# Sums over channels and over probability tiles moved from TensorE and GpSimd to VectorE

## What was changed

VectorE adds the four channel tiles of the second normalisation (`x2`, then its centred squares) into one tile, and TensorE multiplies that one tile. The spread of the head scale uses 32 of the 128 rows for each tile of channels. In groups 0 to 2 VectorE adds probability tiles 6 and 7 into `late`, and TensorE sums `late` and `acc` at the end of the group. In group 3 VectorE adds tiles 0 to 5 into `acc`, GpSimd adds none, and tiles 6 and 7 go to TensorE. The key chunks are split anew between the steps, and the first two output products come two steps later.

```diff
@@ -186,8 +186,10 @@
 LAG = 2
 N_STEP = G * KT
 
-N_ACC = [6, 6, 6, 5]
+N_ACC = [6, 6, 6, 1]
 ACC_BEFORE = [sum(N_ACC[:g]) - g for g in range(G + 1)]
+BY_DVE = [(7,), (7,), (7,), (1, 2, 3, 4, 5)]
+DVE_BEFORE = [sum(len(k) for k in BY_DVE[:g]) for g in range(G + 1)]
 N_PLACED = 16 * (3 * GH + 1)
 
 
@@ -199,7 +201,7 @@
 N_FIRST = NS + 6
 N_KEYS = G * HALF
 
-K_FILL = [2, 6, 8, 12, 16, 24]
+K_FILL = [2, 5, 7, 10, 13, 16, 24]
 
 
 
@@ -212,7 +214,7 @@
 
 
 TURN_BEHIND = {NS + 1: 0} | {(g + 1) * NS: g for g in range(1, G - 1)}
-OUT_AT = {KT * (G - 1) + PAIRED * g: g for g in range(G - 2)}
+OUT_AT = {KT * (G - 1) + PAIRED * (g + 1): g for g in range(G - 2)}
 COPY_AT = 2 * PAIRED
 
 
@@ -313,6 +315,7 @@
     hr = at("hr", pH + 1024, [P, OWN])
     rstd2 = at("rstd2", pH + 1024, [P, OWN])
     xc2 = at("xc2", pM + 1032, [P, ET, OWN])
+    sum2 = at("sum2", pH, [P, OWN])
     xn2 = at("xn2", pM + 10256, [P, ET, OWN])
     sx2 = at("sx2", pM, [P, ET, Q])
     xk = at("xk", pV + 1032 * 4, [P, ET, Q])
@@ -327,6 +330,7 @@
               enumerate((pV, pM + 6160, pA + 4096, places["c"]))]
     q_rows = at("q_rows", pS, [NR, G, GH, Q], F32R)
     pt = [at(f"pt{i}", p, [P, GH, Q]) for i, p in enumerate((pM + 4096, pS + 2 * SLOT, pS + 2 * SLOT + 1024, pS + 3 * SLOT))]
+    late = at("late", places["maa1"], [P, GH, Q])
     acc = [at(f"acc{i}", pM + 2048 + 1024 * i, [P, GH, Q]) for i in range(2)]
     o = at("o", pS + 4 * SLOT, [P, G, 2 * Q])
     maskf = at("maskf", places["maa1"], [1, S2], F32R)
@@ -382,6 +386,7 @@
     hmean_filled, hcentred, hvar_filled = (sem(n) for n in ("hmean_filled", "hcentred", "hvar_filled"))
     hrstd_filled = sem("hrstd_filled")
     haffine, gated, wo_filled, x2_ready = sem("haffine"), sem("gated"), sem("wo_filled"), sem("x2_ready")
+    x2_summed = sem("x2_summed")
     xk_ready, xr_ready = sem("xk_ready"), sem("xr_ready")
     fk_filled, relu_ready, kk_ready, fr_filled = (sem(n) for n in ("fk_filled", "relu_ready", "kk_ready", "fr_filled"))
     rr_ready, fv_filled, mixed_out, x3_ready = (sem(n) for n in ("rr_ready", "fv_filled", "mixed_out", "x3_ready"))
@@ -393,6 +398,7 @@
     scores_filled, scores_read, max_turned = (sem(n) for n in ("scores_filled", "scores_read", "max_turned"))
     max_taken, scored, exp_done = (sem(n) for n in ("max_taken", "scored", "exp_done"))
     max_placed = [sem(f"max_placed{g}") for g in range(G)]
+    late_added = sem("late_added")
     pv_done, added, summed, sum_inverted = sem("pv_done"), sem("added"), sem("summed"), sem("sum_inverted")
     o_read, o_normed, out_filled = sem("o_read"), sem("o_normed"), sem("out_filled")
     out_done, out_stored = sem("out_done"), sem("out_stored")
@@ -919,8 +925,10 @@
 
                     act.wait_ge(pv_done, step - NPT + 1)
                     g0, kt0 = (step - NPT) // KT, (step - NPT) % KT
-                    if kt0 < N_ACC[g0]:
+                    if kt0 < N_ACC[g0] and N_ACC[g0] > 1:
                         act.wait_ge(added, ACC_BEFORE[g0] + max(kt0, 1))
+                    else:
+                        act.wait_ge(late_added, DVE_BEFORE[g0] + (1 if g0 < G - 1 else BY_DVE[g0].index(max(kt0, 1)) + 1))
                 e = EXP + 2 * (step % 2)
                 act.activation(pt[step % NPT][:].rearrange("p (e j) q -> p e (j q)", e=2), bank[:, e:e + 2, :], ACT.Exp,
                                scale=SCALE).then_inc(exp_done, 1)
@@ -1127,15 +1135,26 @@
             dve.wait_ge(haffine, m + 1)
             dve.wait_ge(gate_ready, m + 1)
             dve.tensor_tensor(att[:, m, :], att[:, m, :], g_sb[:, m, :], ALU.mult).then_inc(gated, 1)
+        def add_tiles(of, m, made, before):
+
+            dve.wait_ge(made, before + m + 1)
+            if m >= 2:
+                dve.wait_ge(x2_summed, (ET - 1 if of is hsq else 0) + m - 1)
+            dve.tensor_tensor(sum2[:], of[:, 0, :] if m == 1 else sum2[:], of[:, m, :], ALU.add).then_inc(x2_summed, 1)
+
         dve.wait_ge(x_own_loaded, 32)
         for m in range(ET):
             dve.wait_ge(wo_filled, m + 1)
             dve.tensor_tensor(x2[:, m, :], x2[:, m, :], bank[:, m, 0:OWN], ALU.add).then_inc(x2_ready, 1)
+            if m >= 1:
+                add_tiles(x2, m, x2_ready, 0)
         dve.tensor_scalar(maskf[:], mask8[:], 1.0, -MASKED, ALU.subtract, ALU.mult).then_inc(mask_made, 1)
         dve.wait_ge(mean_filled, 1)
         dve.wait_ge(x2_ready, ET)
         for m in range(ET):
             dve.tensor_tensor(xc2[:, m, :], x2[:, m, :], bank[:, MEAN2, 0:OWN], ALU.subtract).then_inc(centred, 1)
+        for m in range(1, ET):
+            add_tiles(hsq, m, squared, ET)
         key_parts(1, 0)
         dve.wait_ge(rstd_ready, SECOND_LN)
         for m in range(ET):
@@ -1205,8 +1224,25 @@
             dve.wait_ge(sum_inverted, g + 1)
             dve.tensor_tensor(o[:, g, 0:Q], o[:, g, 0:Q], rsum[:, g % 2, :], ALU.mult).then_inc(o_normed, 1)
 
+        def add_late(g, kt):
+
+            step = g * KT + kt
+            if g < G - 1:
+                dve.wait_ge(*((summed, g) if g >= 1 else (key_placed[G - 1], N_PLACED)))
+            elif kt == 1:
+                dve.wait_ge(summed, g - 1)
+            else:
+                dve.wait_ge(late_added, DVE_BEFORE[g] + kt - 1)
+            dve.wait_ge(exp_done, step + 1)
+            to = late if g < G - 1 else acc[g % 2]
+            before = acc[g % 2] if g == G - 1 and kt > 1 else pt[(step - 1) % NPT]
+            dve.tensor_tensor(to[:], before[:], pt[step % NPT][:], ALU.add).then_inc(late_added, 1)
+
+        late_behind = {N_FIRST + AHEAD * KT * (g + 1) - 1: g for g in range(G - 2)}
         query_low_part(0)
         for tile in range(N_SCORE):
+            if tile - 1 in late_behind:
+                add_late(late_behind[tile - 1], KT - 1)
             if tile in TURN_BEHIND:
                 take_maxima(TURN_BEHIND[tile])
             maximum(tile)
@@ -1218,9 +1254,17 @@
             if made in LAST_KEYS and LAST_KEYS[made] % ET == ET - 1:
                 key_parts(G - 1, LAST_KEYS[made] // ET - (G - 1) * HALF)
         take_maxima(G - 1)
-        for g in range(G - 1):
-            invert_sum(g)
-            normalise(g)
+        invert_sum(0)
+        normalise(0)
+        add_late(G - 2, KT - 1)
+        invert_sum(1)
+        normalise(1)
+        for kt in (1, 2, 3):
+            add_late(G - 1, kt)
+        invert_sum(G - 2)
+        add_late(G - 1, 4)
+        normalise(G - 2)
+        add_late(G - 1, 5)
 
         dve.wait_ge(summed, G)
         dve.wait_ge(o_normed, G - 2)
@@ -1544,21 +1588,19 @@
         key_fill(K_FILL[2])
         pe.wait_ge(rstd_ready, HEAD_LN)
         for m in range(ET):
-            rows(bank[:, m, 0:OWN], [(con[:, C_HBC + m * P:C_HBC + (m + 1) * P], hr[:])]).then_inc(hrstd_filled, 1)
+            q = slice(QUAD * m, QUAD * (m + 1))
+            rows(bank[:, m, 0:OWN], [(con[q, C_HBC + m * P:C_HBC + (m + 1) * P], hr[q, :])]).then_inc(hrstd_filled, 1)
         key_fill(K_FILL[3])
         pe.wait_ge(*weight_loaded("Wo"))
         pe.wait_ge(scaled, ET)
         by_input(lambda m: bank[:, m, 0:OWN], W["Wo"], lambda t: att[:, t, :], gated, wo_filled)
-        for t in range(ET):
-            pe.wait_ge(x2_ready, t + 1)
-            ins = pe.matmul(bank[:, MEAN2, 0:OWN], mean_w[:], x2[:, t, :], start=(t == 0), stop=(t == ET - 1))
-        ins.then_inc(mean_filled, 1)
         key_fill(K_FILL[4])
-        for t in range(ET):
-            pe.wait_ge(squared, ET + t + 1)
-            ins = pe.matmul(bank[:, VAR2, 0:OWN], mean_w[:], hsq[:, t, :], start=(t == 0), stop=(t == ET - 1))
-        ins.then_inc(var_filled, 1)
+        pe.wait_ge(x2_summed, ET - 1)
+        rows(bank[:, MEAN2, 0:OWN], [(mean_w[:], sum2[:])]).then_inc(mean_filled, 1)
         key_fill(K_FILL[5])
+        pe.wait_ge(x2_summed, 2 * (ET - 1))
+        rows(bank[:, VAR2, 0:OWN], [(mean_w[:], sum2[:])]).then_inc(var_filled, 1)
+        key_fill(K_FILL[6])
         pe.wait_ge(*weight_loaded("fWk"))
         by_input(lambda m: bank[:, m, 0:Q], W["fWk"], lambda t: xk[:, t, :], xk_ready, fk_filled)
         pe.wait_ge(*weight_loaded("fWr"))
@@ -1652,15 +1694,13 @@
 
         def attend(step):
             g, kt = step // KT, step % KT
-            ins = value_products(step)
-            if kt >= N_ACC[g]:
-                if g == G - 1 and kt == N_ACC[g]:
-                    pe.wait_ge(o_read, G - 1)
-                ins = sum_rows(g, pt[step % NPT], g == G - 1 and kt == N_ACC[g], False)
-            ins.then_inc(pv_done, 1)
+            value_products(step).then_inc(pv_done, 1)
 
         def sum_group(g):
             pe.wait_ge(added, ACC_BEFORE[g + 1])
+            pe.wait_ge(late_added, DVE_BEFORE[g + 1])
+            if g < G - 1:
+                sum_rows(g, late, False, False)
             sum_rows(g, acc[g % 2], False, True).then_inc(summed, 1)
 
         def output_product(t):
@@ -1712,9 +1752,10 @@
             if step in OUT_AT:
                 output_product(OUT_AT[step])
```

(3 more changed lines are left out.)

## The program it belongs to

```python
# layer 0: an RWKV block (token shift, decayed state, gate), whose end is
a4 = att.reshape(b, l, 32, 16)
att = ((a4 - mean(a4)) * rsqrt(var(a4) + EPS)).reshape(b, l, 512) * gn_w + gn_b   # "head" normalisation
x = x + att * g @ Wo.T
xn2 = layer_norm(x, ln2_w, ln2_b)          # the second normalisation: mean and variance over 512 channels
sx2 = token_shift(xn2, state[:, i0])
rr = sigmoid((xn2 + sx2 * ffn_maa_r) @ ffn_Wr.T)
kk = square(relu((xn2 + sx2 * ffn_maa_k) @ ffn_Wk.T))
x = x + rr * (kk @ ffn_Wv.T)
# layer 1: attention to 1024 context tokens, 16 heads of 32
a = layer_norm(audio_kv, ln_gamma, ln_beta)
Q, K, V = heads(x @ Wq.T), heads(a @ Wk.T), heads(a @ Wv.T)
attn = softmax(where(mask, Q @ K.T * 32 ** -0.5, -inf))
return x + tanh(gate) * (attn @ V) @ Wo.T
```

## The kernel as it stood

| what | value |
|---|---|
| measured, median of 3 | 271.48 us (271.24 to 292.5) |
| the profiled execution's own time | 274.49 us |
| span in the profile, slowest core | 272.7 us |
| PE, TensorE matmuls | 251.8 us busy (92%) |
| DVE, VectorE | 193.0 us busy (71%) |
| POOL, GpSimd | 139.7 us busy (51%) |
| ACT, ScalarE | 115.3 us busy (42%) |
| chain that ended last | PE 81%, DVE 7%, DMA 5% |

### Its profile

The page is one execution under the profiler, slowest core; times in us unless marked ns, Lnnn a source line. Parts: engine busy times, 40 slices in busy tenths (PEclk is TensorE's granted clock), DMA queues, the critical chain, the costliest instruction groups (busy, mean ns, idle before and its releaser), DMA issues.

```text
span 272.7 us, 4136 instructions; the slowest of 8 cores (271.5 to 272.7 us)
## 1 busy us (share of the span) xinstructions
PE 251.8 (92%) x1522; PEld 174.9 (64%) x1522; DVE 193.0 (71%) x342; ACT 115.3 (42%) x211; POOL 139.7 (51%) x100
## 2 busy tenths in 40 slices
PE   0699989999999999999999999997888999999993
PEld 0545758876543676676678888885755565666762
DVE  2599896999599899898561477048889767677062
ACT  2378304784450812413350263106506455556440
POOL 1000540098398899999664000220017979687940
PEclk9999999988699999999999999999999999999999
DMA  6999984699996486301860784784034700000002
GB/s 127 272 311 330 298 286 150 151 264 289 236 250 168 102 240 130 100 2 35 270 160 0 178 207 109 174 192 152 1 77 106 170 2 0 3 0 3 0 2 78
DMA packets 17380, 38.35 MB, mean 141 GB/s; under 512 B 2782, under 2 KB 4735, under 8 KB 16976
## 3 DMA queue, kind: packets, MB, share of 16 engines
q1 hardware_dynamic: 16768, 36.51, 51.3%
q10 hardware_dynamic: 592, 1.59, 1.7%
HBM read 29.87 MB, written 1.06 MB: 113 GB/s over the span
## 4 chain that ended last, share of the span: by engine, by line
PE 81%; DVE 7%; DMA 5%; SPq 3%; issue 1%; ACT 1%; ACTq 0%
PE bank L1242 16%; PE bank L1606 7%; PE bank L1361 6%; PE bank L1649 5%; PE bank L1362 5%; PE bank L1363 5%; PE bank L1629 5%; PE bank L1253 5%; DMA ctok<-in_ctok 4%; PE bank L1374 4%; PE bank L1430 3%; PE bank L1449 3%; PE bank L1674 3%; SPq L459 3%; PE bank L1438 3%; PE bank L1291 2%
## 5 line engine op out<-in xcount | busy, mean ns | idle before, releaser
L1187 DVE TENSOR_REDUCE mx<-bank 128x1 f32<-128x512 f32 x64 | 41.8, 686 | 10.6 <-PE bank L1606 9.3
L1046 DVE TENSOR_TENSOR_SCAN st<-bank,kv 128x256 f32<-128x256 f32 x64 | 40.4, 674 | 4.1 <-POOL rs L647 4.1
L925 ACT ACTIVATE pt<-bank 128x1024 f32<-128x1024 f32 x32 | 31.4, 1025 | 24.6 <-PE bank L1629 23.8
L647 POOL TENSOR_TENSOR rs<-st,r_sb 128x514 f32<-128x514 f32 x32 | 37.9, 1192 | 6.8 <-PE bank L1374 5.1
L678 POOL TENSOR_TENSOR acc<-acc,pt 128x1024 f32<-128x1024 f32 x15 | 35.9, 2396 | 3.2 <-ACT pt L925 2.3
L1606 PE MATMUL bank<-k_rows,q_rows 97*128 97x512 f32 x64 | 26.5, 447 | 5.5 <-DVE mx L1187 2.9
L1036 DVE TENSOR_TENSOR kv<-vb,bank 128x512 f32<-128x512 f32 x32 | 21.8, 683 | 4.1 <-DMA vb<-v_rows 2.0
L1606 PEld LDWEIGHTS bank<-k_rows,q_rows 97*128 97x128 f32 x64 | 11.4, 187 | 16.5 <-issue 9.7
L1629 PE MATMUL bank<-q_rows,k_rows 98*128 98x256 f32 x128 | 18.8, 288 | 0.7 <-ACT pt L925 0.4
L1629 PEld LDWEIGHTS bank<-q_rows,k_rows 98*128 98x128 f32 x128 | 17.3, 189 | 2.6 <-ACT pt L925 1.0
L661 POOL MEMSET q_rows<- 2x4096 f32 x1 | 3.5, 3507 | 29.3 <-PE bank L1242 29.3
(11 more groups left out here) (209 smaller groups left out, 552.6 us busy)
## 6 DMA issues: line engine op xcount, KB each, us to landing
vb<-v_rows SPq DMA_DIRECT2D x16, 512.0 KB, 7.9
k_rows<-k_part SPq DMA_DIRECT2D x48, 128.0 KB
ctok<-in_ctok SPq DMA_DIRECT2D x2, 1024.0 KB, 10.8
w_Wv<-in_Wv SPq DMA_DIRECT2D x2, 1024.0 KB, 14.4
w_Wk<-in_Wk SPq DMA_DIRECT2D x2, 1024.0 KB, 15.7
c<-in_cT SPq DMA_DIRECT2D x2, 1024.0 KB, 17.1
w_Wo<-in_Wo SPq DMA_DIRECT2D x2, 1024.0 KB, 6.6
w_Wr<-in_Wr SPq DMA_DIRECT2D x1, 1024.0 KB, 19.2
```

The costliest lines, as they stand in the source:

```text
L647: pool.tensor_tensor(rs[:, u % NRS], st[:, u % 2], r_sb[:, u // NPAIR, :].unsqueeze(1).to_broadcast([P, PAIR, OWN]), ALU.mult).then_inc(rs ...
L925: act.activation(pt[step % NPT][:].rearrange("p (e j) q -> p e (j q)", e=2), bank[:, e:e + 2, :], ACT.Exp, scale=SCALE).then_inc(exp_done, 1)
L1046: ins = dve.tensor_tensor_scan(st[:, u % 2, i, 1:OWN], bank[:, WPS + m // 2, m % 2 * KV:(m % 2 + 1) * KV], kv[:, u % 2, i, :], 0.0, ALU.mu ...
L1187: dve.reduce_max(mx[:, g % 2, i % HALF, n:n + 1], bank[:, tile % 2, :], AX.X).then_inc(scores_read, 1)
```

## A guess before measuring

TensorE was taken to set the time, VectorE often next, with the second normalisation a relay between them. 271.5 - 0.8 + 1.2 - 0.5 + 0.5 = 271.9 us; forecast 271.7 us, range 269.3 to 273.7 us.

## Measured

The edit saved 0.86% of the run time.

The changed kernel takes 269.41 us (median of 5 runs); the kernel before, run beside it, 271.95 us. The ratio is 0.9914, with a 95% interval of 0.9899 to 0.9930: 0.9% or 2.3 us faster, where 271.7 us had been forecast. One run of each kernel was far slower (292.5 and 297.52 us); the ratio leaves these two out, the medians do not. The forecast's range, 269.3 to 273.7 us, still holds the measured time; its direction, no gain, was wrong.

What follows compares the result with a forecast made beforehand.

Steps and rivals of the forecast that it cites:

- The rival of 268.5 us: Whole kernel: late adds fit VectorE's idle time, normalisation yields nearly all 3 us, group 3 runs freely; no separate chance given.
- kept 0.8 us: Second normalisation: gain counted after waits for VectorE's adds, the variance product ending near 155.2 us instead of 155.9 us.
- the 32-row spread: Second normalisation, head scale spread with 32 rows: may save TensorE 1 us more, beside 1.3 us twice from the sums.
- the cost of 1.2 us: Attention groups 0 and 1: each group ends 0.6 us later through VectorE's late add, plus 1.2 us in all.
- The doubled price: Attention groups 0 and 1: VectorE's late add, about 1.3 us alone, takes perhaps twice that beside GpSimd.
- the 0.5 us gained: Last group: GpSimd's adds go and TensorE has about 0.9 us less work, of which 0.5 us counts as gain.
- the 0.5 us lost: End of last group: VectorE's inversion, add, normalisation and another add before the last sum closes make that path 0.5 us later.

## Looking back

### Why the prediction was wrong

The prediction's terms added up to 271.9 us, 0.4 us more than the 271.5 us before, and it forecast 271.7 us. The kernel took 269.41 us, and 0.9914 of the time of the kernel before (271.95 us beside it), which is 2.3 us less. The 2.3 us come from two places: 1.34 us from the normalisation stage (from the product with the carried state to the first FFN product, 35.00 us before and 33.66 us after), and 0.9 us from the final store, where an 8 KB instruction fetch used to stand between the packets of the output. Against the sum, about 1.1 us is a loss in attention groups 0 and 1 that did not come, 0.9 us is the store, and 0.5 us is the normalisation. All three errors point the same way, and the range held the time only because it was 4.4 us wide. The rival of 268.5 us had the first of them right, that the late adds fit into idle time; it was wrong in taking nearly 3 us from the normalisation.

- **The final store was not in the sum.** The prediction priced what engines compute, and nothing for the length of their programs. Before the change a fetch fell at 270.8 us, between the packets of the store, and the time from the issue of the store to the end was 4.2 us; afterwards it fell at 241.9 us and that time was 3.3 us. On all eight cores it is 4.12 to 4.40 us before and 3.25 to 3.36 us after. The cause was shown both ways. The kernel before with 26 idle instructions added to VectorE, and nothing else, ran at 0.9968 of its time, its end cut to 3.25 to 3.52 us. The changed kernel with 102 idle instructions added, which put the fetch back, had an end of 4.04 to 4.68 us again. The Trainium skill, "Runtime: NRT & Kernel Launch", section "Instruction fetch mechanics", says that each sequencer drives its own DMA queue to fetch the next page while it executes the current one. The traces agree that the fetches go by DMA while the engine works on. The Trainium skill gives the blocks there as 16 KiB or 256 instructions; VectorE's here were 8 KB, and with 102 instructions added the last one came 128 records of VectorE later (571 in place of 443), so here the measurement decides.
- **The normalisation stage: right mechanism, too small a size.** The prediction held that TensorE's saving would mostly turn into waits for VectorE, and kept 0.8 us. TensorE had 3.7 us less work and the stage became 1.34 us shorter. The term mis-sized was the 32-row spread, of which the prediction counted up to 1 us of work but expected little at the end: with the spread put back to 128 rows the stage took 34.55 us instead of 33.66 us, so that product alone is worth 0.89 us. The pre-added sums, together with the new split of the key chunks, bring about 0.45 us out of 2.6 us saved, because the variance product then waits 1.28 us for VectorE's adds, as foreseen. How the 0.45 us divides between the sums and the split was not tried; 0.24 us of it is won ahead of the Wo product, where only the split differs.
- **Groups 0 and 1: the cost of 1.2 us did not come.** The step that failed was the overlap: how much of VectorE's idle time was there to take the late add. The prediction took 0.37 us, the idle time ahead of the maxima of that round, and set the rest of an add of 1.3 to 2.6 us against the 0.43 us that TensorE saves. The add took 1.26 and 1.21 us, the low end, which by the prediction's own terms would still have cost about 0.5 us for each group. But VectorE had also been idle for 1.48 us behind those maxima. The add did delay the next maxima, and TensorE did wait for them (0.77 us); in that round two sum products (0.86 us) were gone, and in the next, where one came back, its waits for VectorE were shorter. Two rounds together took 7.97 us instead of 7.91 us in group 0 and 7.93 us instead of 7.91 us in group 1. With the attention part alone the whole stretch from the second FFN product to the store took 100.01 us, against 100.04 us. The doubled price did not come either: GpSimd's own adds had ended by 216.93 us, 0.18 us after the late add began, in group 0, and at 231.24 us, before it began, in group 1.
- **The last group: neither the 0.5 us gained nor the 0.5 us lost.** Fewer sum products were to give 0.5 us, and a longer path through VectorE at the end was to take it back. Their sum of zero was right: from the same product of scores (242.50 us before, 238.69 us after), the store was issued 25.98 us and 25.89 us later. The two terms were not right, so this is luck: the closing sum did not wait for VectorE's chain of adds, whose last one ended at 258.94 us together with the last exponential (258.91 us), and the work taken from TensorE brought no more than 0.1 us.
- **The late add of group 2 did meet GpSimd.** It took 3.35 us in the profile, from 244.60 to 247.95 us, while GpSimd's last add ended at 246.87 us. The rest, 1.1 us, is about the time of such an add with GpSimd at rest (1.16 to 1.24 us). This pushed an inversion and a multiply back, but the output products that need them had been moved two steps later, and nothing at the end moved. The Trainium skill, "SBUF — State Buffer", section "SBUF: two separate sides", describes the port pair that both engines use as an exclusive lock, held for a whole instruction, which a VectorE operation with two inputs in SBUF competes for when the GpSimd operation reads SBUF; the 3.35 us, with their end 1.1 us behind GpSimd's last add, agree.

### What to carry to other kernels

When an edit changes only how many instructions an engine has, look at where the instruction fetches fall, above all in the last microseconds, where nothing hides a delayed store. A difference of 0.3% that seems to belong to an edit may be this; a control with idle instructions in the old kernel tells it. In a relay between engines, price the saving by how much earlier the next link starts: here 3.7 us of TensorE work were worth 1.34 us, and the shortest of the edits (two lines for the 32-row product) was worth the most of them. And look for an engine's idle time on both sides of the place where work is added, not only ahead of it.

### What the runs showed of the hardware

- An instruction fetch of 8 KB in the middle of a 0.5 MB store made the time from store issue to the end 0.9 us longer, though the packet itself took only 0.3 to 0.9 us. On the profiled core before, 285 of the store's 288 packets had ended by 271.01 us, and the last three began behind the 8 KB packet and ended at 271.72 us. That is 0.7 of the 0.9 us; where the rest comes from stays open.
- Counting the records of VectorE, waiting ones included, this fetch came when 438 to 444 of them had started on the profiled cores of all kernels without the 102 added instructions: at 229.8, 241.9, 243.8, 247.7, 253.5 and 270.8 us. With those it came at 571 (267.8 us), 128 further on. The kernel before had 444 in all, so it ended just behind the mark. Which engine a packet of q14 serves is not written in the trace; it is read from these counts and from the fact that padding VectorE alone moved this packet. Other packets of q14 did not follow VectorE: two came when ScalarE had started about 168 and 188 records, in every kernel.
- Four products with 32 rows each and 128 columns, each on its own 32 of the 128 rows, occupied TensorE for 0.65 us, and the same with 128 rows for 1.74 us. Ahead of the 32-row ones TensorE stood idle for 0.3 us more, so the gain was 0.77 us.
- 102 waiting instructions of VectorE, in two idle places, were not free: they started 0.10 us apart, and 51 of them ahead of the residual add lengthened the stage by 0.54 us.
